# Experts: the spread routing weights are multiplied with the expansion taken from PSUM

### What is the reference?

```
combine = zeros((T, 32)).at[rows, topk_idx].add(topk_w)   # 6 of 32 experts per token
h = square(relu(einsum('th,eih->tei', x, up_w)))          # 32 experts x 64 hidden units
h = h * combine[:, :, None]
moe_out = einsum('tei,ehi->th', h, down_w)
shared = square(relu(x @ shared_up_w.T)) @ shared_down_w.T   # 256 hidden units, no weight
```

### What was edited?

VectorE's multiply takes its first operand from the PSUM bank, where ScalarE reads it too, instead of from the relu in SBUF; it applies the maximum with zero itself. Since the bank is now read by two engines, the first layer of chunk n, which overwrites the bank of chunk n-4, waits for both. ScalarE's relu, GpSimd's product and all other waits stay as they are, among them VectorE's wait for the relu of its chunk.

```diff
@@ rise(n)
                 if n >= 4:
                     pe.wait_ge(relu, n - 3)
+                    if chunk(n - 4)[2] is not None:
+                        pe.wait_ge(scaled, chunk(n - 4)[2] + 1)
                 pe.matmul(bank[:, n % 4, :], up[:, m, :], xT[:, i * BLK:(i + 1) * BLK], start=True, stop=True)\
                   .then_inc(up_done, 1)
@@ VectorE, for every routed chunk
                     dve.wait_ge(crep_in[q % SPREADS], 16 * (q // SPREADS + 1))
-                    dve.tensor_tensor(rc[:, n % BUFS, :], r[:, n % BUFS, :], crep[:, q % SPREADS, :], ALU.mult)\
+                    dve.scalar_tensor_tensor(rc[:, n % BUFS, :], bank[:, n % 4, :], 0.0, crep[:, q % SPREADS, :], ALU.max, ALU.mult)\
                        .then_inc(scaled, 1)
```

### What did one profiled run look like?

The page is one execution under the profiler, slowest core; times in us unless marked ns, Lnnn a source line. Parts: engine busy times, 40 slices in busy tenths (PEclk is TensorE's granted clock), DMA queues, the critical chain, the costliest instruction groups (busy, mean ns, idle before and its releaser), DMA issues. The chain is left out here.

```text
span 3747.3 us, 96346 instructions
## 1 busy us (share of the span) xinstructions
PE 3408.4 (91%) x38746; PEld 1679.6 (45%) x38746; DVE 2911.8 (78%) x3894; ACT 2312.5 (62%) x4560; POOL 1195.8 (32%) x1911
## 2 busy tenths in 40 slices
PE   6885999999999999997898684999999999999998
PEld 3442444444444444444676582444444444444445
DVE  5776788888888888883765996888888888888874
ACT  3663677677777767674233541777777777677773
POOL 5552222232222222310687263232222222332202
PEclk9997999999999999998999895999999999999999
DMA  4222222222322222211443002222322222222310
GB/s 102 75 74 68 55 63 56 59 57 59 73 60 63 55 64 55 60 43 49 115 136 111 1 1 69 57 59 56 74 61 65 55 65 55 59 57 59 69 24 24
DMA packets 178101, 230.91 MB, mean 62 GB/s; under 512 B 33380, under 2 KB 119400, under 8 KB 177400
## 3 DMA queue, kind: packets, MB, share of 16 engines
q1 hardware_dynamic: 177480, 224.15, 24.9%
q10 hardware_dynamic: 176, 0.61, 0.1%
HBM read 61.50 MB, written 4.19 MB: 18 GB/s over the span
## 5 line engine op out<-in xcount | busy, mean ns | idle before, releaser
L600 ACT ACTIVATE cross_Pr<-cross_sT 128x512 f32<-128x512 f32 (+1 forms) x3584 | 1833.6, 563 | 767.9 <-PE cross_sT L520 767.0
L663 DVE TENSOR_REDUCE cross_nm<-cross_ring 128x2 f32<-128x802 f32 x2048 | 1975.0, 991 | 322.0 <-PE cross_ring L486 293.6
L520 PE MATMUL cross_sT<-cross_Q,cross_K 64*128 64x256 bf16 x13312 | 1044.2, 273 | 48.2 <-ACT cross_Pr L600 42.1
L539 PE MATMUL cross_oT<-cross_Pr,cross_V 128*9 128x256 f32 x13312 | 1030.2, 381 | 0.0
L520 PEld LDWEIGHTS cross_sT<-cross_Q,cross_K 64*128 64x128 bf16 x13312 | 511.5, 95 | 770.3 <-ACT cross_Pr L600 637.2
L486 PE MATMUL cross_ring<-cross_K,cross_Q 64*128 64x401 bf16 x4096 | 662.3, 337 | 61.3 <-DMA cross_K<-cross_kparts 32.5
L407 POOL TENSOR_TENSOR cross_mp<-cross_nm,cross_one 128x8 bf16<-128x8 f32 x128 | 25.9, 202 | 1372.1 <-DVE cross_nm L668 1372.1
L539 PEld LDWEIGHTS cross_oT<-cross_Pr,cross_V 128*9 128x9 f32 x13312 | 198.2, 88 | 412.2 <-issue 245.7
L486 PEld LDWEIGHTS cross_ring<-cross_K,cross_Q 64*128 64x128 bf16 x4096 | 199.3, 94 | 201.9 <-DVE cross_nm L663 107.0
L867 POOL TENSOR_TENSOR moe_hh<-moe_r,moe_rc 128x512 f32<-128x512 f32 x128 | 188.1, 1483 | 74.3 <-DVE moe_rc L1075 74.3
L1075 DVE TENSOR_TENSOR moe_rc<-moe_r,moe_crep 128x512 f32<-128x512 f32 x128 | 130.2, 1025 | 98.5 <-ACT moe_r L962 70.5
(11 more groups left out here) (264 smaller groups left out, 3008.8 us busy)
## 6 DMA issues: line engine op xcount, KB each, us to landing
cross_K<-cross_kparts SPq DMA_DIRECT2D x1152, 100.1 KB, 2.3
moe_crep<-moe_routes SPq DMA_DIRECT2D x128, 256.0 KB, 3.8
cross_in<-in_ctx_T_dram SPq DMA_DIRECT2D x32, 600.4 KB, 5.7
self_QK<-self_parts SPq DMA_DIRECT2D x144, 128.0 KB, 2.8
cross_Q<-cross_qparts SPq DMA_DIRECT2D x288, 64.0 KB, 2.1
self_in<-in_x_T_dram SPq DMA_DIRECT2D x16, 128.0 KB, 2.3
cross_Q<-cross_mst SPq DMA_DIRECT2D x128, 16.0 KB, 1.8
moe_routes<-moe_cT SPq DMA_DIRECT2D x4, 512.0 KB, 4.5
```

The costliest lines, as they stand in the source:

```text
L520: mm = pe.matmul(sT[0:r, cfg.sT_bank(b, u + j), (c % 2) * S:(c % 2 + 1) * S], K[ROWS * j:ROWS * (j + 1), pair, t, s:s + r], Q[ROWS * j:ROW ...
L539: mm = pe.matmul(oT[32 * j:32 * j + VR, 0:S], V[0:r, b % VB, c, 4 * g + j, :], Pr[0:r, slot, (c % 2) * S:(c % 2 + 1) * S], start=(c == 0), ...
L600: act.activation(Pr[0:r, u % NPR, 0:nc_ * S], sT[0:r, cfg.sT_bank(b, u), 0:nc_ * S], ACT.Exp).then_inc(exped, 1)
L663: dve.tensor_reduce(nm4[:, g % 2, t, :, pk, blk], R.rearrange("p (j n) -> p j n", j=2)[:, :, 0:cfg.block], AX.X, ALU.max, negate=True).the ...
```

### How long did it take before?

| | us |
|---|---|
| median of 3 runs | 3744.61 |
| lowest and highest run | 3744.37, 3751.35 |
| the profiled execution | 3749.12 |
| its span (first to last instruction) | 3747.3 |

### What happened to the run time?

New time over old: 0.9943, so faster.

The changed kernel takes 3725.85 us (median of 6 runs, 3724.19 to 3726.43) against 3746.62 for the kernel before in the same comparison: ratio 0.9943, 95% interval 0.993 to 0.9956. That is 20.8 us off, where 15.2 was forecast; 3729.4 was the predicted time, and 3725.85 lies in the range of 3721 to 3740. The profiled execution took 3725.78 us, its span 3724.0.

What follows compares the result with a forecast made beforehand. TensorE was taken as the bound in most chunks, losing time where VectorE and GpSimd hold each other up. Routing stretch 7.0 + late blocks 7.2 + tail 1.0 = 15.2 us off 3744.6 gives 3729.4; range 3721 to 3740.

Steps and rivals of the forecast that it cites:

- The bound and the mechanism: Expert stage: TensorE loses time where VectorE's multiply and GpSimd's product, both reading two SBUF operands, run one after the other.
- Routing stretch: 22 chunks while the second half of the routing is worked off: 7.0 of 11.5 us lost come back (5.4 to 8.8).
- a chunk with a wide step: Routing stretch: a 768-column routing step holds GpSimd 0.80 us, making 2.07 a chunk, 0.32 over; 2.5 us for eight.
- TensorE's lead: Routing stretch: up to 2.4 us of delay absorbed before a chunk's second layer, most of it spent when the scan comes.
- Late blocks: Four blocks with only a layernorm to carry: the 1.8 us lost in each comes back, 7.2 us; bounds half and all.
- the 0.6 us to spare: Late blocks: GpSimd's product would end at 1936.9, TensorE needs it at 1937.5, so no wait is left.
- Tail: Last second-layer matmuls of the stage: they end 1.0 us earlier without L1075 in the way; bounds 0 and 1.0.
- The added wait: TensorE, first layer of chunk n, for VectorE's multiply of chunk n-4: always met, cost 0; other end 0.24 us each.
- rival 3: The added wait shows ahead of the first layer in 124 chunks, 29.8 us at 0.24 each: 3759.2 us; chance 0.05.
- Rival 1: VectorE's multiply still queues behind GpSimd, keeping its median of 0.94 us; nothing moves, 3744.6 us; chance 0.12.
- What stays: ScalarE's relu, the first load's 15.5 us and a late landing that held VectorE for 3.95 us remain.
- Rival 2: With VectorE quicker, late load landings show at once; two more at 4 us leave 7.2 us gain: 3737.4; chance 0.06.

Runs made afterwards that it cites:

- Experiments 1 and 2: Against the kernel before: 1, the new operation with its operand left in SBUF, ratio 0.9998; 2, the old operation with its operand from PSUM, ratio 0.9941.
- experiment 5: The changed kernel with half a multiply more (256 columns into a spare tile) before each VectorE multiply: 3733.28 us, ratio 0.9964.
- experiment 3: The kernel before with nothing but TensorE's added wait ahead of the first layer: ratio 0.9996 (0.9987 to 1.0005).
- late alone: The changed kernel with the change in blocks 3 to 7 only, blocks 0 to 2 multiplying from SBUF as before: 3733.32 us, ratio 0.9964.
- experiment 8: Both kernels traced once more, and the kernel before with seven buffers for the spread weights instead of four: the latter 3743.73 us, ratio 0.9995.

### Why was the prediction right?

*The bound and the mechanism* held. Experiments 1 and 2 show that the place of one operand makes the gain. The wait can be read from the trace of the kernel before: 78 of its 128 multiplies take longer than 0.70 us, and each of these ends 0.54 to 0.55 us after the GpSimd instruction that ran when it started. On the rule of the Trainium skill that spoke against it ("VectorE: DVE Perf Modes", the section on the TRN2 errata, 65 ns more from PSUM as an estimate) the measurement decides: 692 ns in the median over 128 executions from PSUM, and 691 for the one that it was taken from the earlier trace rows, against a median of 691 from SBUF in the 50 multiplies of the kernel before that take no longer than 0.70 us. What the SBUF page of the Trainium skill says ("SBUF — State Buffer", the section Who interferes with whom), that a VectorE instruction with two SBUF inputs contends with a GpSimd instruction that reads SBUF and that one with at most one such input, outside the modes that use two ports, doesn't, agrees with experiments 1 and 2: 1715 ns at the longest against 693.

*Routing stretch*: 7.0 us forecast, 8.6 measured. The main term that was too large is the 2.07 us of a chunk with a wide step. VectorE and GpSimd in the kernel after:

```profile
1806.41 1.24 DVE L1003 TENSOR_TENSOR moe_cum<-moe_cum,moe_left 128x768 f32<-128x768 f32 x1
1807.69 0.69 DVE L1077 SCALAR_TENSOR_TENSOR moe_rc<-moe_bank,moe_crep 128x512 f32<-128x512 f32 x1
1808.30 1.31 DVE L1005 TENSOR_TENSOR moe_eq<-moe_eq,moe_cum 128x768 f32<-128x768 f32 x1
```
```profile
1804.19 8.50 POOL L867 TENSOR_TENSOR moe_hh<-moe_r,moe_rc 128x512 f32<-128x512 f32 x4 [1.10 <-DVE moe_rc L1077]
```

The waiting has moved from the multiply into the routing steps: L1003 takes 1.24 us, where such a step took 0.94 with nobody in the way. Four GpSimd products, the longest of them 2.66 beside the scan, take 8.50: the other three 1.95 each, and not 2.07. Over eight such steps that would be 1.0 of the 1.6 us (an estimate); the rest I put down to TensorE's lead, which I had taken as mostly spent. 2.9 us of loss stay and not 4.5.

*Late blocks*: 7.2 forecast, 7.4 measured, and step by step as worked out. In the kernel after, GpSimd and then TensorE:

```profile
1915.49 0.19 POOL L855 TENSOR_TENSOR moe_rstd<-moe_mv,moe_eps 128x4 f32<-128x4 f32 x1
1915.77 1.01 POOL L857 TENSOR_TENSOR moe_rstd<-moe_rstd,moe_half_neg 128x4 f32<-128x4 f32 x1
1916.74 1.27 POOL L867 TENSOR_TENSOR moe_hh<-moe_r,moe_rc 128x512 f32<-128x512 f32 x1
1919.54 3.73 POOL L867 TENSOR_TENSOR moe_hh<-moe_r,moe_rc 128x512 f32<-128x512 f32 x3 [1.53 <-DVE moe_rc L1077]
```
```profile
1919.67 1.05 PE L916 MATMUL moe_bank<-moe_down,moe_hh 128*128 128x128 f32 x8
...
1921.42 1.05 PE L916 MATMUL moe_bank<-moe_down,moe_hh 128*128 128x128 f32 x8
```

Beside the earlier trace rows, L855 takes 0.19 instead of 0.64, and the product that had lost 1.8 us ends near 1920.8 (1919.54 + 1.27), 0.6 us before its matmuls at 1921.42: the 0.6 us to spare. The half multiply of experiment 5 stands in that chain twice, an estimated 0.34 us each time, so 0.68 against the 0.6; 0.2 us of the block were lost there.

*Tail*: 1.0 us, as forecast; the last 32 matmuls run without a gap:

```profile
2023.02 4.08 PE L916 MATMUL moe_bank<-moe_down,moe_hh 128*128 128x128 f32 x32
```

*The added wait*: 0, shown by experiment 3; rival 3 falls. Rival 1 falls with the first line of the tile view of the kernel after.

*What stays* is the step that failed. The prediction kept the late landing of block 2 in the time and gave its going away only a place in the range. It did go in both traces of the changed kernel, and block 2 became 4.3 us shorter (some 3 to 4 of them for the landing, an estimate: 2.8 in the trace of late alone, and all but the 0.4 of block 3). That is most of the 7.0 us by which the 22.2 in the traces exceed the sum of 15.2; the rest are 1.6 in the routing stretch, 0.4 in block 3, which the sum had left out, 0.2 in the late blocks, and scatter. Without the 4 us that the range allowed for this, its low end would have been 3725.6, just below the measured 3725.85. Rival 2 had the sign the wrong way round: with a quicker VectorE the longest landing fell from 10.1 us to 6.5 and 6.8, though the median stayed about where it was (3.8 before, 4.0 and 3.9 after). Why the landing goes with the slower kernels is not shown; what the traces have on it stands under experiment 8.

### What carries over to other kernels?

Where VectorE and GpSimd work side by side, look for instructions of one that end a fixed time after the end of the other: here a duration that varied from 0.66 to 1.70 us for the same shape was a wait in disguise, and it cost both engines. Where one of VectorE's two operands is in PSUM anyway, try reading it there: that ended the wait here. The bank is then held longer, which was free here (experiment 3), as the order of TensorE already implied the new wait. Price such a change stretch by stretch: a second multiply for every chunk cost 10.1 us in the routing stretch, where VectorE is full, and 0.8 us in a late block, where it has gaps.

### What did the runs show of the hardware that was not expected?

Among the 256 KB loads behind the second refill of the routing weights the longest takes 8.9 to 12.0 us to land, where the median of all is 3.8, in six of the seven traces of the slower kernels, always at the same place of the program. In the second trace of the kernel before, this held VectorE for 3.40 us:

```profile
1859.89 0.69 DVE L1075 TENSOR_TENSOR moe_rc<-moe_r,moe_crep 128x512 f32<-128x512 f32 x1 [3.40 <-DMA moe_crep<-moe_routes]
```

The five traces in which the routing stretch takes 41 to 46 us don't have it. The 16 KB packet of the instruction queue, beside these loads, takes 3.0 to 5.5 us in the six and 0.9 to 1.6 us in the others; which of the two delays the other is open.
